# A recurrent layer as one unrolled pipeline, its finish on VectorE, and experts pipelined

## The diff under test

- The recurrent layer becomes one loop of 12 steps, unrolled: in step s TensorE transposes chunk s+1, projects chunk s and makes the output product of chunk s-3; VectorE normalizes chunk s+2, gates s-3, finishes s-4, scans s-2 and convolves s-1; ScalarE follows the same numbering.
- ssm_b and ssm_c are multiplied together ahead of the scan, so that the term with ssm_d is part of one VectorE operation; GpSimd keeps the bias add alone, after the gate of its chunk. The residual gets a buffer of its own, and the gate's output goes where the ssm_d term was.
- H is finished on VectorE, in three passes over a chunk (`finish`), two chunks ahead of the product. The square-root table is loaded at the recurrent layer's end.
- The experts' up products of the next group are put between the steps of one group, and the weight units are loaded in that order.

```diff
-            if inst == 1:
-                @block.gpsimd
-                def _(pool):
-                    with pool.Fori(0, NCH) as n:
-                        hc = Hb[:, ds(n * TPC, TPC), :]
-                        xc = X[:, ds(n * TPC, TPC), :]
...
+                def finish(n, steps):
+                    xc = X[:, ds(n * TPC, TPC), :]
+                    steps.add(nc.vector.tensor_tensor(xc, xc, lnb[:, None, :].to_broadcast([P, TPC, D]), ALU.add))
                     for t in range(TPC):
-                        k = (n % NCH) * TPC + t
-                        i = nc.vector.tensor_scalar(Hb[:, ds(k, 1), :], Hb[:, ds(k, 1), :], mvH[:, ds(k, 1), 0:1],
-                                                    rH[:, ds(k, 1)], ALU.subtract, ALU.mult)
-                    i.then_inc(sem("H_normed"), 1)
+                        k = n * TPC + t
+                        i = nc.vector.scalar_tensor_tensor(Hb[:, ds(k, 1), :], Hb[:, ds(k, 1), :], mvH[:, ds(k, 1), 0:1],
+                                                           lnw[:, None, :], ALU.subtract, ALU.mult)
+                    steps.add(i)
+                    steps.wait()
+                    for t in range(TPC):
+                        k = n * TPC + t
+                        i = nc.vector.scalar_tensor_tensor(X[:, ds(k, 1), :], Hb[:, ds(k, 1), :], rH[:, ds(k, 1)],
+                                                           X[:, ds(k, 1), :], ALU.mult, ALU.add)
+                    steps.add(i)
+                    steps.wait()
 
...
-                        dve.wait_ge(sem("fin_done"), n + 1)
+                        finish(n, s)
...
-                        dve.wait_ge(sem("fin_done"), n + 3)
-                        stats(dve, steps, (n + 2) % NCH)
+                    if inst and more:
+                        finish(n + 2, steps)
+                        stats(dve, steps, n + 2)
...
-                with dve.Fori(0, NCH // 2) as i:
+                with dve.Fori(0, NCH // 2 - inst) as i:
                     chunk(2 * i, 0)
                     chunk(2 * i + 1, 1)
+                if inst:
+                    chunk(NCH - 2, 0, False)
+                    chunk(NCH - 1, 1, False)
...
+        LAST_STEP = NCH + 4
...
+            rn = sb("rn", [P, 2, TPC, D], stack=s2)
+            bv, oT = ([W["hT"][:, 4 * par + 2 * m:4 * par + 2 * m + 2, :] for par in range(2)] for m in range(2))
...
+                            i = nc.scalar.activation(bv[n % 2][:, k, :], vT[:, k, ds(n * CH, CH)], ACT.Copy, scale=through[:, k:k + 1])
...
+                    turned(0)
+                    for s in range(LAST_STEP):
+                        if there(s - 2):
+                            scan_input(s - 2)
+                        if there(s + 1):
+                            turned(s + 1)
+                        if there(s):
+                            project_out(s)
+                        if there(s - 2):
+                            gate_input(s - 2)
+                        if there(s - 3):
+                            residual(s - 3)
+                    act.preload_act_table(ACT.Sqrt)
...
+                    turn(0)
+                    for s in range(LAST_STEP):
+                        if there(s + 1):
+                            turn(s + 1)
+                        if there(s):
+                            project(s)
+                        if there(s - 3):
+                            output(s - 3)
...
+                    for n in range(NCH):
                         pool.wait_ge(sem("rn_ready"), n + 1)
-                        nc.gpsimd.tensor_tensor(rn[:, par, :, :], rn[:, par, :, :], ob[:, None, :].to_broadcast([P, TPC, D]),
+                        pool.wait_ge(sem("gated"), n + 1)
+                        nc.gpsimd.tensor_tensor(rn[:, n % 2, :, :], rn[:, n % 2, :, :], ob[:, None, :].to_broadcast([P, TPC, D]),
...
+                    s.add(nc.vector.tensor_tensor(through[:, :], c0[:, SB, :], c0[:, SC, :], ALU.mult))
...
+                    def convolve(n):
+                        dve.wait_ge(sem("uv_saved"), min(n + 2, NCH))
+                        dve.wait_ge(sem("t1_ready"), n + 1)
+                        v = lambda o, k: vT[:, k, ds(n * CH + o, CH)]
+                        for k in range(KD):
+                            steps.add(nc.vector.scalar_tensor_tensor(t1[:, n % 2, k, :], v(1, k), col(W1, k), t1[:, n % 2, k, :], ALU.mult, ALU.add))
+                        steps.wait()
+                        for k in range(KD):
+                            i = nc.vector.scalar_tensor_tensor(v(0, k), v(2, k), col(W2, k), t1[:, n % 2, k, :], ALU.mult, ALU.add)
+                        i.then_inc(sem("conv_done"), 1)
+
+                    def scan(n):
+                        par = n % 2
+                        dve.wait_ge(sem("bv_ready"), n + 1)
+                        if n:
+                            dve.wait_ge(sem("y_done"), n)
+                        for k in range(KD):
+                            steps.add(nc.vector.tensor_tensor_scan(hs[:, par, k, :], decays[:, k, :], bv[par][:, k, :],
+                                                                   hs[:, 1 - par, k, CH - 1:CH], ALU.mult, ALU.add))
+                        steps.wait()
+                        for k in range(KD):
+                            i = nc.vector.scalar_tensor_tensor(vT[:, k, ds(n * CH, CH)], vT[:, k, ds(n * CH, CH)], col(SD, k), hs[:, par, k, :],
+                                                               ALU.mult, ALU.add)
+                        i.then_inc(sem("y_done"), 1)
+
+                    def gate(n):
+                        dve.wait_ge(sem("gate_ready"), n + 1)
+                        if n > 1:
+                            dve.wait_ge(sem("wo_done"), n - 1)
+                        nc.vector.tensor_tensor(oT[n % 2], cols_of(n), uT[:, ds(n, 1), :, :].rearrange("p a k c -> p (a k) c"),
+                                                ALU.mult).then_inc(sem("gated"), 1)
+
+                    def output(n):
+                        dve.wait_ge(sem("rnb_ready"), n + 1)
+                        dve.wait_ge(sem("wo_done"), n + 1)
+                        nc.vector.tensor_tensor(Hb[:, ds(n * TPC, TPC), :], rn[:, n % 2, :, :],
+                                                ps[:, 6:8, :].rearrange("p b (t d) -> p (b t) d", d=D), ALU.add).then_inc(sem("h_saved"), 1)
+                        dve.wait_ge(sem("h_saved"), n + 1)
+                        stats(dve, gsteps, n, Hb, mvH)
...
+                    for step in range(LAST_STEP):
+                        if there(step + 2):
+                            norm(step + 2)
+                        if there(step - 3):
+                            gate(step - 3)
+                        if there(step - 4):
+                            output(step - 4)
+                        if there(step - 2):
+                            scan(step - 2)
+                        if there(step - 1):
+                            convolve(step - 1)
 
...
+    def unit_order():
+        order = [(0, 0), (0, 1)]
+        for g in range(1, GROUPS):
+            order += [(g, 0), (g, 1), (g - 1, 2)]
+        order.append((GROUPS - 1, 2))
+        return [(g, kind, half) for g, kind in order for half in range(2)]
+
+    ORDER_OF_UNITS = unit_order()
+
+    def units_until(g, kind):
+
+        return ORDER_OF_UNITS.index((g, kind, 1)) + 1
...
-            g, kind, half = u // 6, u // 2 % 3, u % 2
+            g, kind, half = ORDER_OF_UNITS[u]
...
+                    def up(g, m):
+                        nonlocal u
+                        if g or inst:
+                            pe.wait_ge(sem(("u_saved", "g_saved")[m]), g0 + g)
+                        for k in range(KD):
+                            arrived()
+                            for b in range(2):
+                                for j in range(4):
+                                    i = nc.tensor.matmul(ps[32 * j:32 * j + 32, 2 * m + b, :], hT[:, k, :],
+                                                         ring[:, u % RING, j * F + b * CH:j * F + (b + 1) * CH],
+                                                         start=(k == 0), stop=(k == KD - 1))
                             i.then_inc(sem("unit_used"), 1)
-                            pe.wait_ge(sem("unit_used"), inst * UNITS + u)
-                            pe.sem_inc(sem(("u_up", "g_up")[m]), 1)
+                            u += 1
+
+                    def picks(g):
...
+                    def down(g):
...
+                    up(0, 0)
+                    up(0, 1)
+                    for g in range(GROUPS):
+                        if g + 1 < GROUPS:
+                            up(g + 1, 0)
+                        picks(g)
+                        if g + 1 < GROUPS:
+                            up(g + 1, 1)
+                        down(g)
...
+                    def save_up(g):
+                        dve.wait_ge(sem("unit_used"), inst * UNITS + units_until(g, 0))
```

(130 more changed lines are left out.)

106 lines of the change are left out of this document (32 added, 74 removed).

## What the kernel has to compute

```python
def scan_layer(x, ...):                    # x of shape (1, 4096, 256)
    u, v = split(x @ in_proj_w + in_proj_b)
    v = silu(v)
    v = depthwise_conv3(v, conv_w, conv_b)           # along the sequence
    h_t = a * h_(t-1) + ssm_b * v_t                  # a = sigmoid(logit_a)
    y_t = ssm_c * h_t + ssm_d * v_t
    out = (u * silu(y)) @ out_proj_w + out_proj_b
    return layernorm(out + x) * ln_w + ln_b
...
def slot_layer(x, ...):                    # 16 slots, one expert each, F = 1024
    o = q + attention(q, x, x)
    h = layernorm(o) * g + b
    y = (silu(h @ e_W1 + e_b1) * silu(h @ e_Wg + e_bg)) @ e_W2 + e_b2
    o = o + y
    return attention(x, o, o)
...
x = x + 0.5 * ffn(layernorm(x))
x = x + scan_layer(layernorm(x))
x = x + 0.5 * ffn(layernorm(x))
x = x + 0.5 * slot_layer(layernorm(x))
x = x + self_attention(layernorm(x))
x = x + 0.5 * slot_layer(layernorm(x))
```

## The kernel as it stood

| what | us |
|---|---|
| time, median of 3 (lowest, highest) | 4222.41 (4219.52, 4222.53) |
| the profiled execution's own time; its span | 4221.39; 4219.6 |
| TensorE / VectorE / ScalarE / GpSimd busy | 3907.2 / 3299.7 / 2513.4 / 340.8 |
| granted TensorE clock, 320 to 420 us; 420 to 530 us; 530 to 640 us | 0.76; 0.83; 1.00 of full speed |
| VectorE busy in the same three stretches | 84.45 of 100; 64.26 of 110; 57.62 of 110 |
| VectorE, one chunk: normalization; gate; residual; statistics; combination of scan and ssm_d term, each with GpSimd idle | 1.37; 1.22; 1.21; 1.41 + 0.38 + 0.17; 1.42 |
| the same with GpSimd busy beside it: normalization of a chunk; gate; combination | 2.82 to 7.57; 2.68 to 3.09; 1.89 to 2.01 |
| TensorE, one chunk: transposes; output product | 1.04; 3.72 |

### Its profile

One profiled execution on the slowest core, in us unless ns is written; L12 is line 12 of the kernel. 1 busy time (PEld: TensorE's weight loads), 2 busy tenths in 40 slices (PEclk: granted clock), 3 DMA queues, 4 the chain that ended last, 5 costly groups with the idle time before them and its releaser, 6 DMA issues. The chain is left out here.

```text
span 4219.6 us, 76531 instructions
## 1 busy us (share of the span) xinstructions
PE 3907.2 (93%) x25948; PEld 1537.5 (36%) x25948; DVE 3299.7 (78%) x5709; ACT 2513.4 (60%) x4706; POOL 340.8 (8%) x401
## 2 busy tenths in 40 slices
PE   8985798878889999999999999999999999998878
PEld 5643465545512222222222222222222222224546
DVE  3248554327789999999999999999999999963416
ACT  1234112202607888888888888888888888885202
POOL 0013310001630000000000000000000000000001
PEclk9997899878959999999999999999999999999879
DMA  3000003350411101101101101101011011002261
GB/s 96 0 0 0 0 0 119 122 238 22 138 34 24 31 5 28 31 5 28 31 5 28 29 7 28 25 12 27 13 24 27 5 30 29 5 9 98 110 276 40
DMA packets 85534, 187.62 MB, mean 44 GB/s; under 512 B 20472, under 2 KB 45592, under 8 KB 82248
## 3 DMA queue, kind: packets, MB, share of 16 engines
q1 hardware_dynamic: 85320, 184.35, 14.5%
HBM read 162.39 MB, written 17.04 MB: 43 GB/s over the span
## 5 line engine op out<-in xcount | busy, mean ns | idle before, releaser
L1754 DVE TENSOR_REDUCE mp<-ps 128x1 f32<-128x512 f32 x4096 | 2538.2, 682 | 49.8 <-PE ps L1640 33.0
L1559 ACT ACTIVATE pb<-ps 128x512 f32<-128x512 f32 x4096 | 2113.1, 604 | 546.4 <-PE ps L1705 546.2
L1640 PE MATMUL ps<-k_high,q_high 64*128 64x512 bf16 x4096 | 1437.8, 388 | 36.1 <-DMA k_high<-qk_parts 25.0
L1705 PE MATMUL ps<-q_high,k_high 64*128 64x512 bf16 x4096 | 1310.9, 379 | 0.0
L1700 PE MATMUL ps<-q_rest,k_rest 35*128 35x512 bf16 x4096 | 1225.2, 380 | 0.0
L1660 PE MATMUL ps<-pb,vst 128*32 128x512 f32 x8200 | 1092.1, 605 | 0.7 <-ACT pb L1559 0.7
L1700 PEld LDWEIGHTS ps<-q_rest,k_rest 35*128 35x128 bf16 x4096 | 305.2, 93 | 989.8 <-ACT pb L1559 838.7
L1640 PEld LDWEIGHTS ps<-k_high,q_high 64*128 64x128 bf16 x4096 | 383.3, 94 | 636.7 <-DVE mp L1754 493.5
L1705 PEld LDWEIGHTS ps<-q_high,k_high 64*128 64x128 bf16 x4096 | 382.9, 95 | 100.6 <-issue 0.3
L243 ACT ACTIVATE hT<-ps,b 128x512 f32<-128x512 f32 x128 | 87.9, 687 | 312.0 <-PE ps L267 312.0
L1660 PEld LDWEIGHTS ps<-pb,vst 128*32 128x32 f32 x8200 | 161.3, 108 | 236.1 <-ACT pb L1559 197.4
(11 more groups left out here) (308 smaller groups left out, 2557.9 us busy)
## 6 DMA issues: line engine op xcount, KB each, us to landing
ring<-in_e_W SPq DMA_DIRECT2D x16, 2048.0 KB, 18.2
ring_again<-in_e_W SPq DMA_DIRECT2D x16, 2048.0 KB, 18.3
ring<-in_e_Wg SPq DMA_DIRECT2D x8, 2048.0 KB, 22.7
k_high<-qk_parts SPq DMA_DIRECT2D x64, 256.0 KB, 4.3
ring_again<-in_e_Wg SPq DMA_DIRECT2D x8, 2048.0 KB, 22.6
qk_parts<-part SPq DMA_DIRECT2D x32, 384.0 KB, 2.6
k_rest<-qk_parts SPq DMA_DIRECT2D x64, 128.0 KB, 5.9
invb<-inverse_sums SPq DMA_DIRECT2D x32, 256.0 KB
```

Source lines behind the costliest of these rows:

```text
L1559: nc.scalar.activation(pb[:, (4 * kt + j) % PRING, :], ps[:, SC + j, :], ACT.Exp).then_inc(sem("exp_done"), 1)
L1640: nc.tensor.matmul(ps[:, bank(slot), :], q_high[rows, b, block:block + P], k_high[rows, b, c:c + CH], start=True, stop=True).then_inc(sem( ...
L1705: nc.tensor.matmul(ps[:, SC + j, :], k_high[r:r + ROW_TILE, b, keys], q_high[r:r + ROW_TILE, b, queries], start=False, stop=True).then_inc ...
L1754: nc.vector.tensor_reduce(mp[:, tile, c:c + 1], ps[:, MB + (k + phase) % MRING, :], AX.X, ALU.max).then_inc(sem("slot_used"), 1)
```

## Timing with the edit

The edit saved 1.1% of the run time.

The changed kernel takes 4171.52 us (median of 4 runs, 4168.94 to 4177.30) against 4221.09 us: 0.9885 of the time before, 95% interval 0.9867 to 0.9902, so 49.6 us less. The profiled execution's span went from 4219.6 to 4172.1 us.

A forecast was written before the change was run, and what follows sets the result against it. VectorE was taken to bound the scan layer, TensorE staying behind it, and loads the experts. Gains 27 + 10 + 4 + 11 = 52, less 1 for code run once, gave 51 us: 4171 us, range 4156 to 4190.

The forecast's parts named there:

- recurrent layer: Scan layer: VectorE at about 14.5 us a chunk ends it at about 397 against 424, 27 us gained.
- finish on VectorE: Between the layers 10 us gained by VectorE finishing alone; normalizing without GpSimd beside it and less waiting, 4 more.
- the two expert stages: Experts: loads bound the stage; only half a down product left after the last arrival, 5.5 us gained twice, 11.
- code that runs once: Whole kernel: 1 us taken off the summed gain of 52 for code run once.
- GpSimd's remaining add: Scan layer: it falls beside residual and statistics, which GpSimd's work has not stretched; no cost was counted.
- the two phases leave VectorE waiting: Scan layer before the change: the two phases leave VectorE waiting; part of the 27 us gain, not sized alone.
- Steps 4 to 8: Scan layer from 280.7: about 23 us until step 4, 70 for these steps, 22 to drain.
- TensorE held at the lower clock level in the steps: Scan steps: TensorE's waits keep its clock low, 24 us a step, eating all gains, about 4232 us; slower 0.02.

## Looking back

### Why the prediction was right, and where its steps were not

**The sum came out, in part by luck: 4171 us forecast, 4171.5 measured.** The parts alone gave 25.2 us (recurrent layer), 13.0 (finish on VectorE) and 9.8 (experts), 48.0 in sum; all together 49.6. The forecast had 27, 14 and 11, less 1 for code that runs once, which no run shows. In the traces of before and after, the two expert stages gave 3.4 us of their 11, and 5.5 us that no term of the forecast held came in the cross attention, whose code did not change. The four runs of the new kernel lie 8.4 us apart, so half a microsecond between forecast and median says little.

**The main cause: in the recurrent layer, where VectorE sets the pace, its operations are no longer held up by GpSimd.** This layer gives half of the gain, 24.5 us in the traces. VectorE was busy in it for 120.8 us and is busy for 94.3; its idle time went from 22.4 to 24.2. The scan fell from 3.19 to 2.45 us a chunk, the gate, 2.7 to 3.1 us beside GpSimd, takes 1.22, the combination of scan and ssm_d term from 1.9 to 1.42; 4.0 us of the 26.5 are two normalizations and a gate that the old loops made beyond the last chunk. That GpSimd is the cause of the stretching shows in the old order: with the ssm_d term taken from GpSimd and nothing else changed, the layer fell from 140.9 to 131.3 us (the kernel by 9.3), and with GpSimd doing nothing in it to 118.1 (the kernel by 22.0; this run left out the output bias). The new kernel, which keeps the bias add on GpSimd, takes 116.4. So 9.6 us of the 24.5 come from the ssm_d term alone; the other 14.9 need the new order as well, and how they divide between gates that are not held up, waits that are filled and work that is gone is not shown.

Which of the two engines is lengthened goes, in these rows, by which started first. Before, the gate started 0.76 us into GpSimd's add and took 2.68 us; after, it starts 0.44 us ahead of the add and takes 1.22, and the add takes 2.98 instead of 2.35. Before, then after:

```profile
383.31 2.35 POOL L528 TENSOR_TENSOR nbuf<-nbuf,ob 128x1024 f32<-128x1024 f32 x1 [4.79 <-ACT nbuf L466]
384.07 2.68 DVE L612 TENSOR_TENSOR t<-vT,uT 128x1024 f32 x1 [0.72 <-issue]
```

```profile
344.11 1.22 DVE L566 TENSOR_TENSOR hT<-vT,uT 128x1024 f32<-128x1024 f32 x1
344.55 2.98 POOL L513 TENSOR_TENSOR rn<-rn,ob 128x1024 f32<-128x1024 f32 x1 [10.85 <-ACT rn L448]
```

The Trainium skill, page "SBUF — State Buffer", section "Who interferes with whom", says that a VectorE instruction with two inputs in SBUF contends with a GpSimd instruction that reads SBUF, and one with at most one such input, outside the two-port modes, doesn't. The traces agree: scan and gate have two and were stretched, while residual (one of its inputs in PSUM) and statistics took 1.21 and 1.41 us with GpSimd beside them and without. The normalization reads one tensor from SBUF and was stretched too (1.37 to 2.82 us and more); no run here shows which mode it runs in.

**The step that failed: that GpSimd's remaining add would fall where it does no harm.** The prediction placed the bias add beside residual and statistics, at no cost. The residual needs it, so it comes before: ScalarE makes its input only after the gate's input, which waits for the scan, and VectorE then waits 2.2 us a step for the add, 14.4 in all. With the add left out, the new kernel's layer fell from 116.4 to 99.0 us and the kernel to 4155.4: the add costs the layer 17.4 us. The prediction also said that the two phases leave VectorE waiting. That was so, but it shows only with GpSimd out of both orders: the layer is then 19.1 us shorter in the new order (118.1 and 99.0), and VectorE's idle time 9.3 us instead of 23.7. In the new kernel the waits for the add fill that time up again.

**Sizes that were off and cancelled.** The scan was priced at 3.19 us, as it stood in the trace, though the change takes away what stretched it (0.73 a chunk too much). A normalization (1.37) was counted in every step, and the steady steps have none. 1.3 us a step were allowed for semaphores; with the add left out a steady step takes 11.2 us, 0.1 more than its operations. The wait for the add was left out (2.2 a step too little). So a step was forecast at 14.5 us, and in the steady part the gates stand 13.5 us apart. Steps 4 to 8 took 70.2 us where 70 were forecast, the start 20.4 where 23 were, and the drain 28.0 where 22 were; the layer ends at 399.1 us, forecast "about 397", though the forecast's own parts add up to 395.7.

**The finish** was mis-sized little: 10 us forecast up to the next layer's first product and 4 in the layer behind, 11.9 and 4.9 in the two traces, 13.0 by the run that changed it alone. In the kernel before, VectorE normalized beside GpSimd at 14.38 us for three chunks and 6.80 for one; after, three passes and no GpSimd. The two kernels in turn:

```profile
426.20 14.38 DVE L315 TENSOR_SCALAR uT<-uT,mvH,rH 128x256 f32<-128x256 f32 x12
...
443.44 6.80 DVE L148 TENSOR_SCALAR nbuf<-X,mv,rstd 128x256 f32<-128x256 f32 x4
```

```profile
400.13 1.23 DVE L298 TENSOR_TENSOR X<-X,lnb 128x1024 f32<-128x1024 f32 x1
401.27 1.67 DVE L301 SCALAR_TENSOR_TENSOR uT<-uT,mvH,lnw 128x256 f32<-128x256 f32 x4
402.98 1.67 DVE L307 SCALAR_TENSOR_TENSOR X<-uT,rH,X 128x256 f32<-128x256 f32 x4
```

**The experts came near the forecast 11 us by another way.** The prediction had the last load set the end, with half a down product left behind it, 5.5 us earlier in each of two stages. The stages gave 3.2 and 0.2 us in the new kernel's trace and 3.2 each where the experts alone were changed: the whole last down product was left, as the transfers ended at about 865.5 us in the first stage and it started at 866.19. Behind the last up product come the other down product, the picks (7.63) and the last down product (5.11), one after the other on TensorE, 18.5 us with their waits where 15.2 stood before. Moving the picks ahead took the wait for the load away and ended the stage no earlier (106.5 us, 105.1 without). In the second stage the load was waited for longer (2.71 us, 1.36 in the first), and the half product behind it and the last down product ran in 3.56 and 6.18 us, at a granted clock of 0.66 over these 20 us, where the first stage took 1.91 and 5.11. The rest of the gain lies behind the first stage, in the cross attention, whose code did not change: it took 244.4 us before and 238.9 after, with 20 us of it at a granted clock of 0.74 before and 1.00 after. That is not a merit of the new order that one can count on: the same stretch took 245.3 us with the new order and the bias add left out, and 245.7 with the picks ahead. What decides whether the clock falls there stays open.

**The rival, TensorE held at the lower clock level in the steps, did not come while they were full:** the projection took 7.03 us in the full steps (8.42 in the first), at a granted clock of 1.00 between 320 and 340 us. It came in the drain, where the granted clock is 0.59 and 0.67 (360 to 380 and 380 to 400 us): the last three output products, behind waits of 6.6 to 9.8 us, took 6.2 to 6.6 us instead of 3.7. VectorE waited 4.59 us for the last one, so by these rows the lower level cost the layer's end at most some 3 us.

### What to carry to other kernels

When two engines contend, price an operation by its length with the other engine idle, not by its row in the trace, and ask of each offloaded piece which operation it will stand beside and who waits for it. A pipeline's order decides both: eight added pairs of GpSimd products, most of them beside a residual read from PSUM and statistics, cost 3.5 us of layer time, and eight adds on the path of the engine that sets the pace cost 17.4. Before counting a load as the bound of a stage's end, add up the work of the consuming engine that can't start before it.

### What was not expected of the hardware

- The scan (two inputs of 128x512 from SBUF) is stretched by GpSimd too: 2.46 us for two alone, 3.19 beside GpSimd, 4.51 in the old order's last chunk.
- The same matmuls behind the same wait of 2.72 us ran in 2.05 us (four) in one kernel and in 1.10 in another: the clock had fallen in the one and not in the other, in a stretch that was 3.9 to 5.5 us shorter where it had not. What decides it is not shown.
- Eight added pairs of GpSimd products, 2.2 to 3.3 us a pair, beside VectorE's pipeline made the layer 3.5 us longer, and the kernel's time stayed within its spread (4172.4 and 4171.5 us).
- In these rows the engine that starts second is the one that is lengthened: the gate 2.68 us when GpSimd's add was under way, and 1.22 when it started first, with the add at 2.98 instead of 2.35.
